# A routed feed-forward layer after a graph layer: the routing stage in another order, with a plain fp32 second product for the shared expert

## The chip, the cores and the metric

One Trainium2 chip, one of its cores. The time is device microseconds for the whole kernel, from three runs for the kernel before. The profile comes from one execution of its own. TensorE multiplies, VectorE and ScalarE work on rows of 128 partitions, GpSimd works on such rows too and issues the indirect writes, SyncE's queue issues the plain loads.

## The reference

64 graphs of 128 nodes with 128 features. Everything is fp32 at the door.

```python
# x, adj: (64, 128, 128)
x = x + adj @ (layernorm(x) @ weight) + bias
t = layernorm(x)
shared = gelu(t @ W1s + b1s) @ W2s + b2s                 # 128 -> 512 -> 128
rw = softmax(t @ Wr)                                     # 8 experts
topw, topi = top_k(rw, 2); topw /= topw.sum(-1)
h = gelu(einsum('bsd,edf->bsef', t, W1p) + b1p)
priv = einsum('bsef,efd->bsed', h, W2p) + b2p
routed = einsum('bsed,bse->bsd', priv, mask)             # mask holds topw at topi
x = x + shared + routed
```

## The kernel before

Three stages follow one another: routing, tiles, and the sum of parts.

**Routing stage.** The 64 graphs make 16 groups of four. A program of 20 steps and a few more runs on each engine, in which step i works on group i - lag for several lags at once (`steps(step, depth)`, `g[lag]`). For one group the way is: layer norm of x (`stats_of_x`, `moments_of_x`, `variances` on VectorE, `rstd` on GpSimd); the adjacency turned by TensorE (`turn_adj`) and copied by ScalarE with rstd as its scale (`copy_adjT`); `aggregate` and `graph_product` on TensorE; `add_graph` and the second norm (`stats_of_x2`, `moments_of_x2`, `variances`, rstd again, `normalize2`); the normalized rows as a high and a low fp16 half (`x_high` on ScalarE, `x_low` on VectorE), turned by TensorE and copied to `xT` by ScalarE. From `xT` come the router's logits, the two best experts (`top_values`, `top_indices`), the count of rows that go before (`count_before`), the row numbers (`row_numbers`), and GpSimd writes each row, with its weight and its number, to an expert's region in DRAM (`scatter`, L477): eight indirect writes of 128 rows for a group. One rstd instruction (L468) serves two norms, that of a new group and the second one of an older group, and it stands in GpSimd's own order among the writes.

**The shared expert** is computed in the same steps from `xT`: `up` (12 products a group), `gelu`, then the result as a high and a low fp16 half (`high` on ScalarE, `low` on VectorE), then `down` as three fp16 products for each pair of halves, 48 a group.

**The weights** of the nine experts (shared first) are loaded and split in the same stage: `shift_weights` (two fp32 products on TensorE), `sum_weights` (VectorE), `w1_high`, `w2_high` (ScalarE), `w1_low`, `w2_low` (VectorE). All nine are split in steps 0 to 7.

**Tile stage.** 71 tiles of 256 rows of one expert: load, turn, two layers in fp16 halves, indirect writes of the result (L494). It starts when all rows have landed and a table of tiles is made. **Sum of parts:** GpSimd and VectorE add the two parts of each row, ScalarE's queue stores.

Each engine runs its instructions in the order in which the program is written, and that order is a table by hand: the body of each `step` function with its `if i == ...` lines. Semaphores hold an instruction until what it needs is there. Row buffers (`row`, `slots`, `xT`) are two deep, by `g.slot`.

## Time and profile before

| what | us |
|---|---|
| time, median of three runs | 522.82 (522.32 to 524.28) |
| the profiled execution | 524.63 |
| its span, first to last instruction | 522.9 |
| routing stage, to the end of the last row write | 0 to 245.45 |
| tile stage, to the last of its result rows | about 248 to 487 |
| sum of parts | about 487 to 523 |

| engine | busy us | share of the span |
|---|---|---|
| TensorE | 413.9 | 79% |
| VectorE | 340.5 | 65% |
| ScalarE | 360.5 | 69% |
| GpSimd | 348.1 | 67% |

The shares are means over three stages with different limits. How to read the rows further down: a timeline row gives the start, the length, the engine, the line, the operation, what it writes and reads, how many instructions it stands for, and in brackets the idle time of its engine before it with what ended that. TensorE's products are pipelined, so a row's length holds the drain of its last product. In the trace GpSimd is POOL, VectorE is DVE, ScalarE is ACT, TensorE is PE.

### The profile page before, as it was taken

What the parts mean: (1) busy time and instruction counts of PE and PEld (TensorE: products, weight loads), DVE (VectorE), ACT (ScalarE), POOL (GpSimd) and SP (SyncE); (2) the same over time, 40 slices, a digit from 0 to 9 for tenths busy, and PEclk for the clock granted to TensorE, in tenths of its full rate; (3) what the DMA queues carried; (4) which work ended last, traced back from release to release, by engine and by line L of the source; (5) the groups of instructions that cost most, each with busy time, mean ns of one, the idle gap of its engine ahead of it and who ended that gap; (6) DMA issues with size and microseconds to landing.
All of it is one profiled execution on the core that took longest, in us unless ns stands there. A gap on an engine that the chain in (4) does not pass through costs nothing.

```text
span 522.9 us, 15797 instructions
## 1 busy us (share of the span) xinstructions
PE 413.9 (79%) x4593; PEld 326.6 (62%) x4594; DVE 340.5 (65%) x1125; ACT 360.5 (69%) x737; POOL 348.1 (67%) x407
## 2 busy tenths in 40 slices
PE   4886999787888788693799899999999999995000
PEld 1443566566666566463688788888888887884000
DVE  4498399787777777765466567677676766673232
ACT  2256578677676667661598899999999999894000
POOL 6026478888888877766077666777677776776555
PEclk9998699899898998888799999999999999999555
DMA  8749131222222411114355556666565655661899
GB/s 230 199 118 279 49 113 58 63 66 68 62 68 63 134 42 51 50 53 168 127 160 183 182 167 193 190 201 192 191 200 188 196 194 172 201 196 43 292 369 308
DMA packets 63764, 79.40 MB, mean 152 GB/s; under 512 B 8317, under 2 KB 43521, under 8 KB 63722
## 3 DMA queue, kind: packets, MB, share of 16 engines
q1 hardware_dynamic: 46634, 56.84, 34.3%
q0 software_dynamic: 8640, 17.84, 10.7%
q10 hardware_dynamic: 8448, 4.20, 2.7%
q8 instruction: 22, 0.36, 0.3%
q14 instruction: 20, 0.16, 0.1%
HBM read 31.56 MB, written 24.02 MB: 106 GB/s over the span
## 4 chain that ended last, share of the span: by engine, by line
POOL 31%; issue 23%; DVE 11%; DMA 8%; PE 7%; ACT 4%; SPq 3%; POOLq 1%; ACTq 0%; DVEq 0%
POOL routed_parts L494 13%; POOL routed_rows L477 11%; POOL rstd L468 4%; DMA part_t<-routed_parts 4%; PE banks L931 3%; DVE h L1217 3%; DMA rows<-routed_rows 3%; PE banks L946 3%; DVE xs L1120 2%; POOL meta L502 2%; ACT xT L599 2%; POOL part_t L509 1%; DVE x L1129 1%; DVE x L1095 1%; SPq L345 1%
## 5 line engine op out<-in xcount | busy, mean ns | idle before, releaser
L494 POOL DMA_INDIRECT routed_parts<-y,meta x142 | 139.2, 980 | 74.5 <-issue 50.5
L477 POOL DMA_INDIRECT routed_rows<-row,slots x128 | 133.5, 1043 | 45.6 <-issue 35.0
L1334 DVE SCALAR_TENSOR_TENSOR h<-h 128x512 f16<-128x512 f32 x142 | 99.2, 699 | 50.8 <-ACT h L687 45.9
L931 PE MATMUL banks<-xT,w 128*128 128x256 f16 x852 | 118.4, 276 | 3.6 <-ACT h L684 1.1
L946 PE MATMUL banks<-w_t,h 128*128 128x128 f16 x1704 | 106.9, 219 | 1.3 <-DVE h L1334 1.3
L946 PEld LDWEIGHTS banks<-w_t,h 128*128 128x128 f16 x1704 | 100.9, 98 | 3.5 <-DVE h L1334 1.5
L684 ACT ACTIVATE h<-banks 128x512 f32<-128x512 f32 x142 | 83.0, 585 | 23.2 <-PE banks L931 18.4
L687 ACT ACTIVATE h<-h 128x512 f16<-128x512 f32 x142 | 89.5, 630 | 5.0
L931 PEld LDWEIGHTS banks<-xT,w 128*128 x852 | 74.5, 99 | 19.8 <-issue 7.7
L548 ACT ACTIVATE h<-banks 128x512 f32<-128x512 f32 x64 | 37.8, 590 | 33.3 <-DVE h L1217 20.2
L775 PE MATMUL banks<-w,h 128*128 128x128 f16 x768 | 57.1, 235 | 0.0
L775 PEld LDWEIGHTS banks<-w,h 128*128 128x128 f16 x768 | 50.8, 107 | 8.1 <-DVE h L1217 2.3
L697 ACT ACTIVATE y<-y_b,meta 128x128 f32<-128x128 f32 x142 | 48.3, 387 | 4.1 <-DMA routed_parts<-y,meta 3.8
L756 PE MATMUL banks<-xT,w 128*128 128x512 f16 x192 | 50.5, 398 | 0.7 <-ACT h L548 0.7
L468 POOL TENSOR_TENSOR rstd<-veps,half_power 128x8 f32<-128x8 f32 (+1 forms) x18 | 29.1, 1619 | 28.9 <-DVE veps L1088 28.7
L1217 DVE SCALAR_TENSOR_TENSOR h<-h 128x512 f16<-128x512 f32 x64 | 43.7, 687 | 3.0 <-ACT h L557 3.0
L1344 DVE SCALAR_TENSOR_TENSOR y_b<-banks,w_t 128x256 f32<-128x256 f32 x71 | 30.2, 425 | 18.1 <-PE banks L946 16.5
L1120 DVE TENSOR_SCALAR xs<-x,mom,rstd 128x128 f32<-128x128 f32 x64 | 20.1, 379 | 32.7 <-POOL rstd L468 32.7
L557 ACT ACTIVATE h<-h 128x512 f16<-128x512 f32 x64 | 40.1, 626 | 1.5
L917 PE MATMUL banks<-ident,rows 128*128 128x128 f16 x284 | 28.3, 223 | 12.4 <-DMA rows<-routed_rows 12.4
L1330 DVE COPY xT<-banks 128x512 f16<-128x512 f16 x71 | 29.7, 419 | 11.7 <-PE banks L917 11.7
L917 PEld LDWEIGHTS banks<-ident,rows 128*128 128x128 f16 x284 | 20.7, 100 | 18.1 <-DMA rows<-routed_rows 9.9
(119 smaller groups left out, 508.9 us busy)
## 6 DMA issues: line engine op xcount, KB each, us to landing
w_t<-w SPq DMA_DIRECT2D x71, 320.0 KB
rows<-routed_rows SPq DMA_DIRECT2D x71, 130.0 KB
part_t<-routed_parts SPq DMA_DIRECT2D x32, 256.0 KB, 4.8
adj_t<-in_adj SPq DMA_DIRECT2D x16, 256.0 KB, 2.9
out<-x ACTq DMA_DIRECT2D x16, 256.0 KB, 5.7
routed_parts<-y,meta POOLq DMA_INDIRECT x142
w_in<-in_L_ffn_W1p SPq DMA_DIRECT2D x8, 256.0 KB
w_in<-in_L_ffn_W2p SPq DMA_DIRECT2D x8, 256.0 KB
```

Source lines behind the costliest of these rows:

```text
L468: pool.tensor_tensor(rstd[:, norms, :], veps[:, norms, :], half_power[:, norms, :], ALU.pow).then_inc(s_rstd, 1)
L477: pool.indirect_dma_start(routed, bass.IndirectOffsetOnAxis(ap=slots[:, g.slot, r, j:j + 1], axis=0), row[:, g.slot, j, r, :], None).then_ ...
L494: pool.indirect_dma_start(parts, bass.IndirectOffsetOnAxis(ap=meta32[:, t2.slot4, a, 1:2], axis=0), y[:, t2.slot, a, :], None).then_inc(s_ ...
L684: act.activation(h[:, u, :], banks[:, 4 + u, :], ACT.Gelu, scale=1.0 / (XS * WS)).then_inc(t_gelu, 1)
L687: act.activation(h16[:, t0.slot, 0, u, :], h[:, u, :], ACT.Copy, scale=HS).then_inc(t_hhi, 1)
L756: mm = pe.matmul(banks[:, 4 + u % 2, :], w16_at(SHARED * WSPAN, 0, a, u), xT[:, g.slot, b, :], start=m == 0, stop=m == 2)
L775: mm = pe.matmul(bank_y(0)[:, j * D:(j + 1) * D], h16[:, g.slot, b, u, j * NODES:(j + 1) * NODES], w16_at(SHARED * WSPAN, 1, a, u), start= ...
L917: mm = pe.transpose(bank_x[:, b, a * 128:(a + 1) * 128], rows16[:, t.slot4, a, b * D:(b + 1) * D], ident16[:, :])
L931: mm = pe.matmul(banks[:, 4 + u, v * TILE:(v + 1) * TILE], w16_at(at, 0, a, 2 * u + v), xT[:, t0.slot, b, 0:TILE], start=m == 0, stop=m == 2)
L946: mm = pe.matmul(bank[:, p * D:(p + 1) * D], h16[:, t1.slot, b, c // 2, at:at + 128], w2_t[:, t1.slot4, a * F + c * D:a * F + (c + 1) * D] ...
L1217: dve.scalar_tensor_tensor(out=h16[:, g.slot, 1, u, :], in0=h[:, u % 2, :], scalar=HS, in1=h16[:, g.slot, 0, u, :], op0=ALU.mult, op1=ALU. ...
L1334: dve.scalar_tensor_tensor(out=h16[:, t0.slot, 1, u, :], in0=h[:, u, :], scalar=HS, in1=h16[:, t0.slot, 0, u, :], op0=ALU.mult, op1=ALU.su ...
```

## The change

The routing stage gets new orders on all engines and some new forms.

- Weights: one expert is split per one or two steps, at steps 2, 4, 6, 7, 9, 11, 12, 14 and 16 (`WEIGHT_STEPS`), and loaded accordingly. The centering matrix holds the identity too, so the products give the shifted weights directly and `sum_weights` goes; the halves are taken from PSUM.
- The second norm of a group is finished within the step in which its graph result is added: `variances(i + 1)` and rstd of step i + 1 stand in step i. In step 2 group 0's logits, picks, counts and row numbers are taken in the same step.
- The shared expert: `gelu` writes fp32 (`h_s`), the second weight stays fp32 (`w2_s`), `down` is one fp32 product per graph and piece, 16 a group; `high` and `low` go. `up` and `down` come one step later than before.
- `row`, `slots` and `xT` are three deep (`g.slot3`). GpSimd writes the eight rows of one group in one step.
- The padding rows are filled after the first step's rstd; ScalarE does one gelu on zeros at the start.

```diff
+WEIGHT_STEPS = (2, 4, 6, 7, 9, 11, 12, 14, 16)
...
+        self.third, self.slot3 = number // 3, number % 3
...
-        row = sb("row", [128, 2, J, RANKS, ROW])
-        xT = sb("xT", [128, 2, 2, GT], F16)
+        row = sb("row", [128, 3, J, RANKS, ROW])
+        xT = sb("xT", [128, 3, 2, GT], F16)
...
+        h_s = sb("h_s", [128, 2, C, 512])
+        w2_s = sb("w2_s", [128, C, D])
...
             def load_weights(n):
 
-                wait(s_w1sum, n - 1)
-                wait(s_w2hi, n - 1)
-                wait(s_w2lo, n - 1)
+                wait(s_shift, n - 1)
+                wait(s_w2hi, n - 2)
+                wait(s_w2lo, n - 2)
...
             load_x(1)
+            load_adj(Group(1))
             load_weights(0)
-            load_adj(Group(1))
+            load_x(2)
+            load_adj(Group(2))
+            load_b2()
+            load_adj(Group(3))
             load_weights(1)
...
+            for n in range(4, GROUPS):
                 load_adj(Group(n))
+                if n == 5:
+                    load_x(4)
+                for m, i in enumerate(WEIGHT_STEPS[:-2]):
+                    if n == min(i + 4, GROUPS - 1):
+                        load_weights(m + 2)
...
             def step(i, g):
-                rstd_of_step(i)
-                scatter(g[4], 2)
-                scatter(g[4], 3)
-                scatter(g[3], 0)
-                scatter(g[3], 1)
-
-            steps(step, 4)
+                for j in range(J):
+                    if j == (3 if i == 3 else 0):
+                        rstd_of_step(i + 1)
+                    scatter(g[3], j)
+                if i == 0:
+                    make_padding()
+
+            rstd_of_step(0)
+            steps(step, 3)
...
                 wait(s_up, m)
-                wait(s_hlo, m - 2)
-                act.activation(h[:, u % 2, :], banks[:, 4 + u % 2, :], ACT.Gelu,
+                wait(s_down, g.number - 1)
+                act.activation(h_s[:, g.slot, u, :], banks[:, 4 + u % 2, :], ACT.Gelu,
                                scale=1.0 / (XS * WS)).then_inc(s_gelu, 1)
...
             def step(i, g):
...
+                gelu(g[4], 0)
                 if i == 2:
-                    w2_high(3)
-                copy_xT(g[2])
-                if i == 0:
-                    w2_high(0)
-                    w2_high(1)
+                    copy_xT(g[2])
                 copy_adjT(g[0])
...
+                if i - 1 in WEIGHT_STEPS:
+                    w1_high(WEIGHT_STEPS.index(i - 1))
+                if i != 2:
+                    copy_xT(g[2])
+                gelu(g[4], 1)
+                pack_rows(g[2])
+                row_ids(g[2])
+                gelu(g[4], 2)
+                gap_tanh(g[2])
+                copy_zT(g[0])
+                gelu(g[4], 3)
+                if i - 1 in WEIGHT_STEPS[1:]:
+                    w2_high(WEIGHT_STEPS.index(i - 1))
+                x_high(g[1])
...
-                pe.matmul(bank, minus_mean[:, :], w_in[:, n % 2, 0, :], start=True, stop=False)
+                pe.matmul(bank, centering[:, :], w_in[:, n % 2, 0, :], start=True, stop=False)
...
-                wait(s_hlo, g.number * C + u + 1)
-                for j in range(J):
-                    for a, b in PARTS:
-                        mm = pe.matmul(bank_y(0)[:, j * D:(j + 1) * D], h16[:, g.slot, b, u, j * NODES:(j + 1) * NODES],
-                                       w16_at(SHARED * WSPAN, 1, a, u), start=False, stop=u == C - 1,
-                                       skip_group_check=True)
+                wait(s_gelu, g.number * C + u + 1)
+                for j in range(J):
+                    mm = pe.matmul(bank_y(0)[:, j * D:(j + 1) * D], h_s[:, g.slot, u, j * NODES:(j + 1) * NODES],
+                                   w2_s[:, u, :], start=False, stop=u == C - 1, skip_group_check=True)
...
             def step(i, g):
-                up(g[4], 3)
-                up(g[3], 0)
                 if i == 2:
-                    shift_weights(3)
-                graph_product(g[1])
...
+                    turn_x_group(g[2])
+                    turn_adj(g[0])
+                    router_logits(g[2])
+                    graph_product(g[1])
+                    count_before(g[2])
+                else:
+                    up(g[4], 0)
+                    graph_product(g[1])
...
+                up(g[4], 3)
+                down(g[5], 2)
+                if i in WEIGHT_STEPS:
+                    shift_weights(WEIGHT_STEPS.index(i))
+                down(g[5], 3)
...
             def step(i, g):
                 ahead = Group(i + 1) if i + 1 < GROUPS else None
-                if i == 4:
-                    sum_weights(5)
-                top_values(g[3])
...
+                    add_graph(g[1])
+                    moments_of_x(ahead)
+                    stats_of_x2(g[1])
+                    if i != 3:
+                        places_of_picks(g[3])
+                    moments_of_x2(g[1])
+                    if i != 3:
+                        row_numbers(g[3])
+                    variances(i + 1)
...
+                    pick(g[2])
+                    normalize2(g[1])
+                    both_picks(g[2])
+                if i - 1 in WEIGHT_STEPS:
+                    w1_low(WEIGHT_STEPS.index(i - 1))
+                x_low(g[1])
```

How the order moves, at three places. GpSimd's first rows, before; rstd with 128x4 serves one norm, with 128x8 two, DMA is a row write:

```order
L455 MEMSET pad 128x3900
L457 IOTA pad 128x30
L468 TENSOR_TENSOR rstd<-veps,half_power 128x4 x2
L468 TENSOR_TENSOR rstd<-veps,half_power 128x8 x2
L477 DMA routed_rows<-row,slots 69376x130 x4
L468 TENSOR_TENSOR rstd<-veps,half_power 128x8
L477 DMA routed_rows<-row,slots 69376x130 x8
```

The same place on GpSimd now:

```order
L470 TENSOR_TENSOR rstd<-veps,half_power 128x4 x2
L457 MEMSET pad 128x3900
L459 IOTA pad 128x30
L470 TENSOR_TENSOR rstd<-veps,half_power 128x8 x2
L479 DMA routed_rows<-row,slots 69376x130 x6
L470 TENSOR_TENSOR rstd<-veps,half_power 128x8
L479 DMA routed_rows<-row,slots 69376x130 x2
L470 TENSOR_TENSOR rstd<-veps,half_power 128x8
L479 DMA routed_rows<-row,slots 69376x130 x8
```

The padding fill has moved behind two rstds, and six of group 0's eight writes stand ahead of the rstd of step 3, two behind it.

TensorE around the first shared product (three products of `up`, 128x512), before:

```order
L796 MATMUL banks<-adjT,x 128x128 x4
L853 MATMUL banks<-both,earlier 128x32
L854 MATMUL banks<-both,ones 128x32
L857 MATMUL banks<-both,ones 128x24
L857 MATMUL banks<-both,ones 128x16
L857 MATMUL banks<-both,ones 128x8
L756 MATMUL banks<-xT,w 128x512 x3
L808 MATMUL banks<-bias_rows,bias_gain 128x512
L812 MATMUL banks<-wg_centered,zT 128x128 x4
```

The same place on TensorE now, at the border of steps 3 and 4:

```order
L805 MATMUL banks<-wr,xT 128x8 x12
L761 MATMUL banks<-adjT,x 128x128 x4
L723 MATMUL banks<-xT,w 128x512 x3
L773 MATMUL banks<-bias_rows,bias_gain 128x512
L777 MATMUL banks<-wg_centered,zT 128x128 x4
L752 MATMUL banks<-ident,adj_t 128x128 x4
```

The first `up` (L756, now L723) stands ahead of the graph product in both; before it is group 0's in step 3, now in step 4.

TensorE in a later step, before, from the logits (L840) to the graph product of the next step; L775 is `down`:

```order
L840 MATMUL banks<-wr,xT 128x8 x12
L756 MATMUL banks<-xT,w 128x512 x6
L775 MATMUL banks<-w,h 128x128 x12
L796 MATMUL banks<-adjT,x 128x128 x4
L853 MATMUL banks<-both,earlier 128x32
L854 MATMUL banks<-both,ones 128x32
L857 MATMUL banks<-both,ones 128x24
L857 MATMUL banks<-both,ones 128x16
L857 MATMUL banks<-both,ones 128x8
L775 MATMUL banks<-w,h 128x128 x12
L756 MATMUL banks<-xT,w 128x512 x6
L808 MATMUL banks<-bias_rows,bias_gain 128x512
```

The same stretch on TensorE now, in a step with a weight; L741 is `down`, L701 and L702 are the weight's two products:

```order
L805 MATMUL banks<-wr,xT 128x8 x12
L723 MATMUL banks<-xT,w 128x512 x3
L741 MATMUL banks<-w_s,h_s 128x128 x4
L761 MATMUL banks<-adjT,x 128x128 x4
L723 MATMUL banks<-xT,w 128x512 x3
L741 MATMUL banks<-w_s,h_s 128x128 x4
L701 MATMUL banks<-w_in,centering 128x512
L702 MATMUL banks<-b_in,plus_mean 128x512
L741 MATMUL banks<-w_s,h_s 128x128 x4
L723 MATMUL banks<-xT,w 128x512 x3
L773 MATMUL banks<-bias_rows,bias_gain 128x512
```

Twelve fp16 products have become four fp32 ones each time, and the weight's pair stands between the last two pieces of `down`.

## Rows read from the trace of the kernel before

**Rows 1.** The page, part 4: the chain that ended last, its shares by line.

```profile
POOL routed_parts L494 13%; POOL routed_rows L477 11%; POOL rstd L468 4%; DMA part_t<-routed_parts 4%; PE banks L931 3%; DVE h L1217 3%; DMA rows<-routed_rows 3%; PE banks L946 3%; DVE xs L1120 2%; POOL meta L502 2%; ACT xT L599 2%; POOL part_t L509 1%; DVE x L1129 1%; DVE x L1095 1%; SPq L345 1%
```

**Rows 2.** GpSimd over time, one steady step: start, length, instruction, idle before it.

```profile
131.19 1.67 POOL L468 TENSOR_TENSOR rstd<-veps,half_power 128x8 f32<-128x8 f32 x1
133.06 1.09 POOL L477 DMA_INDIRECT routed_rows<-row,slots  x1 [0.20 <-issue]
...
143.52 1.67 POOL L468 TENSOR_TENSOR rstd<-veps,half_power 128x8 f32<-128x8 f32 x1
```

**Rows 3.** GpSimd over time, the start of the program.

```profile
4.67 3.34 POOL L455 MEMSET pad<- 128x3900 f32 x1
...
8.27 1.05 POOL L468 TENSOR_TENSOR rstd<-veps,half_power 128x4 f32<-128x4 f32 x1
...
27.37 1.64 POOL L468 TENSOR_TENSOR rstd<-veps,half_power 128x8 f32<-128x8 f32 x1 [12.23 <-DVE veps L1088]
...
41.64 1.20 POOL L477 DMA_INDIRECT routed_rows<-row,slots  x1 [3.32 <-DVE slots L1210]
...
47.25 2.04 POOL L468 TENSOR_TENSOR rstd<-veps,half_power 128x8 f32<-128x8 f32 x1 [0.63 <-DVE veps L1088]
...
58.34 1.15 POOL L477 DMA_INDIRECT routed_rows<-row,slots  x1 [3.95 <-DVE slots L1210]
...
67.15 2.25 POOL L468 TENSOR_TENSOR rstd<-veps,half_power 128x8 f32<-128x8 f32 x1 [3.88 <-DVE veps L1088]
```

**Rows 4.** GpSimd over time, the end of the routing stage.

```profile
204.90 1.04 POOL L468 TENSOR_TENSOR rstd<-veps,half_power 128x4 f32<-128x4 f32 x1
...
216.33 1.04 POOL L468 TENSOR_TENSOR rstd<-veps,half_power 128x4 f32<-128x4 f32 x1
...
226.00 0.97 POOL L477 DMA_INDIRECT routed_rows<-row,slots  x1 [1.77 <-issue]
...
244.49 0.96 POOL L477 DMA_INDIRECT routed_rows<-row,slots  x1 [0.30 <-issue]
```

**Rows 5.** VectorE over time, the start and one steady step.

```profile
5.11 2.93 DVE L1088 TENSOR_SCALAR veps<-mom 128x4 f32<-128x4 f32 x1
...
23.50 0.69 DVE L1095 TENSOR_TENSOR x<-banks,x 128x512 f32<-128x512 f32 x1 [4.61 <-PE banks L812]
...
26.04 0.69 DVE L1012 TENSOR_TENSOR w<-w_shift,w 128x512 f16<-128x512 f32 x1 [0.52 <-ACT w L540]
...
145.23 1.28 DVE L1120 TENSOR_SCALAR xs<-x,mom,rstd 128x128 f32<-128x128 f32 x4 [2.43 <-POOL rstd L468]
```

**Rows 6.** TensorE over time, the start.

```profile
9.17 2.08 PE L734 MATMUL banks<-w_in,minus_mean 128*128 128x512 f32 x2 [1.54 <-DMA w_in<-in_L_ffn_W2s]
...
18.09 2.08 PE L796 MATMUL banks<-adjT,x 128*128 128x128 f32 x8
...
28.08 1.10 PE L734 MATMUL banks<-w_in,minus_mean 128*128 128x512 f32 x2 [0.38 <-DVE w_shift L998]
...
30.16 0.39 PE L808 MATMUL banks<-bias_rows,bias_gain 64*128 64x512 f16 x1
```

**Rows 7.** TensorE over time, two steady steps.

```profile
144.13 1.46 PE L756 MATMUL banks<-xT,w 128*128 128x512 f16 x6
...
145.84 1.16 PE L812 MATMUL banks<-wg_centered,zT 128*128 128x128 f32 x8
...
148.78 0.61 PE L826 MATMUL banks<-ident,x 128*128 128x128 f16 x8 [1.35 <-issue]
...
149.64 1.51 PE L775 MATMUL banks<-w,h 128*128 128x128 f16 x24
...
151.73 0.46 PE L840 MATMUL banks<-wr,xT 128*128 128x8 f16 x12 [0.57 <-ACT xT L599]
...
155.75 1.46 PE L756 MATMUL banks<-xT,w 128*128 128x512 f16 x6
...
161.11 1.01 PE L826 MATMUL banks<-ident,x 128*128 128x128 f16 x8 [2.06 <-issue]
```

More of the change, by code:

```diff
@@ L200, in build @@
         s_adj_in = [sem(f"adj_loaded{n}") for n in range(2)]
-        s_scattered = [sem(f"rows_scattered{n}") for n in range(2)]
+        s_scattered = [sem(f"rows_scattered{n}") for n in range(3)]
         s_spare, s_padded = sem("spare_written"), sem("padding_written")
@@ L359, in _ @@
                 load_w2(Tile(0, n), slice(n, n + 1))
-            for n in range(2):
-                sp.wait_ge(s_scattered[n], 16 * J * RANKS * GROUPS // 2)
+            for n in range(3):
+                sp.wait_ge(s_scattered[n], 16 * J * RANKS * ((GROUPS + 2 - n) // 3))
             sp.wait_ge(s_padded, 16 * EXPERTS)
@@ L589, in row_ids @@
                     return
-                wait(s_scattered[g.slot], g.half * (16 * J * RANKS))
-                act.activation(row32[:, g.slot, :, :, D + 1], row_id[:, g.graphs, :], ACT.Copy).then_inc(s_dest, 1)
+                wait(s_scattered[g.slot3], g.third * (16 * J * RANKS))
+                act.activation(row32[:, g.slot3, :, :, D + 1], row_id[:, g.graphs, :], ACT.Copy).then_inc(s_dest, 1)
             def copy_xT(g):
@@ L613, in pack_rows @@
                 wait(s_lo, g.done)
-                wait(s_scattered[g.slot], g.half * (16 * J * RANKS))
-                act.activation(row[:, g.slot, :, :, 0:D],
+                wait(s_scattered[g.slot3], g.third * (16 * J * RANKS))
+                act.activation(row[:, g.slot3, :, :, 0:D],
                                x16[:, :, :].bitcast(F32).rearrange("p j (r d) -> p j r d", r=1).to_broadcast(
@@ L1160, in router_weights @@
                 wait(s_tanh, g.done)
-                wait(s_scattered[g.slot], g.half * (16 * J * RANKS))
+                wait(s_scattered[g.slot3], g.third * (16 * J * RANKS))
                 for r in range(RANKS):
-                    last = dve.tensor_scalar(row[:, g.slot, :, r, D], half_tanh[:, :], 0.5 - r, 0.5,
+                    last = dve.tensor_scalar(row[:, g.slot3, :, r, D], half_tanh[:, :], 0.5 - r, 0.5,
                                              ALU.mult, ALU.add)
@@ L1207, in row_numbers @@
                 wait(s_place_of, g.done)
-                wait(s_scattered[g.slot], g.half * (16 * J * RANKS))
+                wait(s_scattered[g.slot3], g.third * (16 * J * RANKS))
                 with nc.allow_low_precision(reason="one row number of those summed is not zero"):
-                    dve.tensor_reduce(slots[:, g.slot, :, :], place_of[:, :, :, :], AX.X,
+                    dve.tensor_reduce(slots[:, g.slot3, :, :], place_of[:, :, :, :], AX.X,
                                       ALU.add).then_inc(s_slots, 1)
-            def low(g, u):
-                if not g:
-                    return
-                wait(s_hhi, g.number * C + u + 1)
-                dve.scalar_tensor_tensor(out=h16[:, g.slot, 1, u, :], in0=h[:, u % 2, :], scalar=HS,
-                                         in1=h16[:, g.slot, 0, u, :], op0=ALU.mult,
-                                         op1=ALU.subtract).then_inc(s_hlo, 1)
             def add_shared(g):
@@ L1319, in step @@
-                if i == 18:
-                    make_table()
-                low(g[3], 0)
-            steps(step, 5)
+            stats_of_x(Group(0))
+            moments_of_x(Group(0))
+            variances(0)
+            steps(step, 6)
             def tile_step(tx, t0, t1, t2):
```

323 lines of the change are left out of this document (93 added, 230 removed).

## The prediction

> **What bounds the kernel now.** I read the chain of waits by line first [rows 1]. The two costliest entries are GpSimd's row writes: L494 in the tile stage, which the change leaves alone, and L477 in the routing stage, which it reschedules. So the question is whether GpSimd sets the routing stage, and from when to when. GpSimd over time answers it. In the steady stage one rstd and eight row writes repeat from 131.19 to 143.52, 12.33 us a step, and in front of the writes stand only 0.20 to 0.30 us of issue [rows 2, 4]. GpSimd waits for nobody there; work taken off the other engines is worth nothing in these steps. Its start is different [rows 3]: the first row write comes at 41.64, and afterwards GpSimd still idles 0.63, 3.95 and 3.88 us for VectorE before the steady stage begins with the rstd at 67.15. At the other end [rows 4] the last write starts at 244.49 and ends at 245.45, with one more hole of 1.77 (1.47 beyond the issue time). After that come the landing of the rows and the tile stage, which I take as unchanged. So there are two quantities to predict: how early GpSimd gets its first rows, and whether anything makes it wait later.
>
> **The change, part by part.** GpSimd's own work stays: 128 row writes, the same rstds. What moves is what feeds it.
>
> *The start.* VectorE adds the first graph product at 23.50 and rstd follows at 27.37 [rows 3, 5]. TensorE shows why so late: from 9.17 it does four weight products and reaches the first aggregate at 18.09 only [rows 6]. These leave the start, apart from one pair in step 2. Then TensorE turns the first adjacency at about 6.9 (after two small constant products), ScalarE copies it with rstd, and the aggregate can begin at about 9.2, 8.9 us earlier. The rstd that precedes this copy waits today until 8.27 for the pad fill, 3.34 us from 4.67; the fill now stands behind the second rstd, and VectorE's variance, 2.93 us long beside the fill, is short again [rows 3, 5].
>
> VectorE's variance lasts as long as the fill beside it lets it [rows 3, 5]. The Trainium skill (SBUF — State Buffer, Who interferes with whom) has the two engines share one port pair as an exclusive lock in some VectorE modes, and the row agrees; by the rule the moved fill, at about 9.2 to 12.5, could hold the small constant operations before the first graph product and cost up to 0.6 us, by the order of the rows nothing.
>
> From aggregate to rstd before: 27.37 - 18.09 = 9.28, of which a weight operation on VectorE and its wait are 0.69 + 0.52 and their handing over some 0.3 [rows 3, 5, 6]: 7.8 remain, so the third rstd starts at 9.2 + 7.8 = 17.0 instead of 27.37.
>
> From there to the fourth rstd lies a step that now also carries group 0's whole way to its row numbers. From an rstd to the turned rows are 148.78 - 143.52 = 5.26, to the logits 151.73 - 143.52 = 8.21 [rows 2, 7]. Logits 0.46, the next graph product at 1.16 plus 0.3 for its bias (an estimate: one of the six products that took 1.46 at 144.13, rounded up), add to rstd 3.87 [rows 3, 5, 7]. Sum 8.2 + 0.5 + 1.5 + 3.9 = 14.1, less 0.4 of queueing that these spans still hold: fourth rstd at 17.0 + 13.7 = 30.7. The low clock is a bound here: eight fp32 records take 2.08 at 18.09 and 1.16 at 145.84 [rows 6, 7], the two levels of 1.2 and 2.4 GHz; the thinner start may stay at the lower one for longer, which I leave at the middle and put at 1.5 us either way. rstd with its handing over takes 133.06 - 131.19 = 1.87 [rows 2], so the first row write starts at 32.6, 9 us before today's 41.64.
>
> *Steps 3 and 4.* GpSimd then writes six rows (7.9 us) and does the rstd of step 3 at 40.5, has two writes left until about 45, and needs the next rstd. That one comes late: the first shared product now heads TensorE's step 4 and waits for the low half of the shared first weight, which VectorE makes behind the normalization, which waits for the rstd at 40.5. Chain: rstd 1.9, normalization 1.28, low half 0.69, three products 0.73 (half of 1.46), graph product 1.5, add to rstd 3.87 less the 1.5 of weight work = 2.4 [rows 3, 5, 7]: 8.5, so rstd at 49.0. GpSimd idles some 4 us once: a new wait, about as long as one of the two old ones.
>
> *The steady steps and the end.* From 49.0: eleven steps of 12.33 are 135.6 [rows 2]; two steps with the short rstd are 2 x 11.43 = 22.9; the last sixteen writes at 1.32 (fourteen intervals between 226.00 and 244.49) are 21.1 [rows 4]. Sum 179.6; the last write ends at 228.6 instead of 245.45, so 16.9 us earlier.
>
> *Does anything else become late?* VectorE loses the four low halves of each step and ScalarE the four high ones, both idle beside GpSimd. TensorE gains work. Today 24 fp16 products take 1.51, so 48 take 3.0 [rows 7]; the new 16 fp32 products take 4.6 by L812's four at 1.16, and 4.2 by the weight pair, whose two fp32 products of 512 columns are eight times 128 columns in 30.16 - 28.08 = 2.08 [rows 6, 7]. I take the middle of 1.2 and 1.6 more, 1.4. The Trainium skill (FP8 and Floating Point Precision, its part on true FP32) speaks against the form itself: four passes for each product where the fp16 halves need three. At 1.51 / 24 a pass that makes an estimate of 4.0, near the rows, and by it the new work would be 1.0 more. TensorE's step from 144.13 to 155.75 is 11.62 with waits of 1.35 and 0.57 in it, so 9.7 of own work; new 11.1. With a weight pair of 2.08 a step holds 13.2, 0.9 over GpSimd's step; the others stay 1.2 under. Seven of the twelve steps 5 to 16 hold a pair, the others give the time back: 0 us as value. Nor does the loop through TensorE close too late: turned rows come 5.3 after an rstd, 11.1 to 13.2 later TensorE is past the next graph product, 2.4 more on VectorE make 18.8 to 20.9, and the rstd that needs this is due two steps after the first, at 24.7. Worst bound: own work is all of GpSimd's step but the waits, 12.33 - 1.92 = 10.4, and 1.6 more, so 12.0 and 14.1: 7 x 1.8 less 5 x 0.3 = 11 us. The third row buffer takes away waits of which today's GpSimd shows none: 0. Weights are loaded one by one later, and their loads are asked for more than half a step ahead of use: 0; the cover gone, a load would add some 3 us once.
>
> *Sum.* The profiled execution took 524.63 (span 522.9 and 1.7 around it); less 16.9 is 507.7. The median of the runs shown is 1.8 lower, so 505.9; I forecast 506. Own range: 501 (full clock at the start, the idle of step 4 gone: 16.9 + 1.5 + 4) to 517 (TensorE's worst bound).
>
> **Rivals.**
> *TensorE sets the step (slower).* If its waits stay in addition to the longer work, steps are 11.1 + 1.9 = 13.0 and 15.1 with a pair. 5 x 0.7 + 7 x 2.8 = 23 us more: 529. The copy of the turned rows now stands behind the copy of the adjacency on ScalarE, which could make 540. For it: after an idle of 2.06 the eight turns took 1.01 instead of 0.61 [rows 7], so a wait can make the work behind it slower too. Against: today's waits are for an rstd that GpSimd delays, and shrink when TensorE comes late. It decides from a mean step above 12.33 + 16.9/12 = 13.7.
> *The start does not come forward.* If loads or constants, not weight products, hold the first aggregate, the first write stays at 41.64 and the end is 41.64 + 228.6 - 32.6 = 237.6: 7.8 gained, 515. For it: the first input rows and constants do arrive in the same microseconds as weights. Against: four weight products of 2.08 fill 8.3 of the 8.9 us ahead of the aggregate [rows 6].
> *The routing stage's end is set elsewhere.* If the tile stage waits for the late weight splits or the table, the gain is given back: 523. Against: the last split falls in step 18 with sixteen writes still to go.
>
> **How the numbers follow.** Forecast 0.74, start not forward 0.09, end set elsewhere 0.06, TensorE 0.11. 0.5% or 2.6 us is about what a measurement of this kernel can tell from no change. Faster: 0.74 + 0.09 = 0.83; within: 0.06; slower: 0.11. The range 499 to 518 holds the first two cases, with 2 us below for cheaper steps; 529 and 523 stay out.
>
> **What would show it.** First row write near 32.6; an idle of some 4 us before the rstd ahead of group 1's rows; then 12.3 us between rstds with only issue time before the writes, in weight steps too; last write ending near 229; from there to the end the same time as before. Wrong if rstds of weight steps lie 13 us or more apart with GpSimd waiting for VectorE's variance, or if the first write stays near 41.

## The result and the profile after

The changed kernel takes 504.54 us (median of four runs, 503.39 to 505.74) beside 523.55 us of the kernel before: ratio 0.9623, 95% interval 0.9578 to 0.9669. The forecast was 506. The profiled execution took 505.74 us with a span of 504.0, against 524.63 and 522.9. The ratios here and below leave out runs in a slower state of the chip, whose times are some per cent longer: one run of the kernel with late weights alone (519.6 us) and two of the kernel before.

The page of the kernel after, its row writes in part 5 (count, then busy sum and mean in ns, then idle before) and its chain by line in part 4, which answers to [rows 1]:

```profile
L479 POOL DMA_INDIRECT routed_rows<-row,slots x128 | 126.3, 987 | 37.4 <-issue 33.8
...
POOL routed_parts L498 13%; PE banks L741 7%; POOL routed_rows L479 7%; PE banks L723 6%; DMA part_t<-routed_parts 4%; DMA rows<-routed_rows 3%; PE banks L777 3%; PE banks L889 2%; PE banks L761 2%; POOL meta L506 2%; PE banks L702 2%; PE banks L701 2%; POOL rstd L470 2%; SPq L342 1%; POOL part_t L513 1%
```

Row writes hold 7% of the chain instead of 11%, and TensorE's lines of the routing stage (L741, L723) now stand in it. The 128 writes last 126.3 us; the page of before has 133.5 for them. The forecast did not hold that.

GpSimd over time, after, the start, the step with the forecast wait, and the end (it answers to [rows 3, 4]):

```profile
5.33 1.05 POOL L470 TENSOR_TENSOR rstd<-veps,half_power 128x4 f32<-128x4 f32 x1 [0.33 <-DVE veps L1030]
...
16.54 1.64 POOL L470 TENSOR_TENSOR rstd<-veps,half_power 128x8 f32<-128x8 f32 x1 [3.23 <-DVE veps L1030]
28.49 1.64 POOL L470 TENSOR_TENSOR rstd<-veps,half_power 128x8 f32<-128x8 f32 x1 [10.32 <-DVE veps L1030]
30.32 1.25 POOL L479 DMA_INDIRECT routed_rows<-row,slots  x1 [0.19 <-issue]
...
48.17 1.67 POOL L470 TENSOR_TENSOR rstd<-veps,half_power 128x8 f32<-128x8 f32 x1 [6.08 <-DVE veps L1030]
...
98.88 1.67 POOL L470 TENSOR_TENSOR rstd<-veps,half_power 128x8 f32<-128x8 f32 x1 [2.95 <-DVE veps L1030]
...
134.88 1.67 POOL L470 TENSOR_TENSOR rstd<-veps,half_power 128x8 f32<-128x8 f32 x1
146.69 1.67 POOL L470 TENSOR_TENSOR rstd<-veps,half_power 128x8 f32<-128x8 f32 x1
159.73 1.67 POOL L470 TENSOR_TENSOR rstd<-veps,half_power 128x8 f32<-128x8 f32 x1 [1.25 <-DVE veps L1030]
...
226.28 0.95 POOL L479 DMA_INDIRECT routed_rows<-row,slots  x1 [0.30 <-issue]
```

The first row write starts at 30.32 instead of 41.64, the wait of step 4 is there (6.08), and the last write ends at 226.28 + 0.95 = 227.23 instead of 245.45, 18.2 us earlier. From there to the end of the span are 276.8 us, before 277.45. So the routing stage carries 18.2 of the 18.9 us between the two profiled executions.

Two readings differ from the forecast. Steps without a wait last 11.8 to 12.2 us, the one shown 146.69 - 134.88 = 11.81, instead of 12.33. And two rstds wait 2.95 and 1.25 us for VectorE's variance (veps), in steps that were forecast to hold only issue time.

### The profile page after: what moved, and what is told of

Its sections match the earlier page's. It is cut to its first block, busy times and chain, and to the rows that moved or that the text cites. A ratio compares the mean times of both kernels' runs of the same rounds, so it can differ in the third digit from the quotient of the medians.

```text
span 504.0 us, 15115 instructions
## 1 busy us (share of the span) xinstructions
PE 419.4 (83%) x4337; PEld 339.9 (67%) x4338; DVE 300.6 (60%) x1049; ACT 323.9 (64%) x672; POOL 341.8 (68%) x409
## 4 chain that ended last, share of the span: by engine, by line
PE 31%; POOL 26%; issue 21%; DMA 8%; SPq 4%; ACT 3%; DVE 2%; POOLq 1%; ACTq 0%; DVEq 0%
POOL routed_parts L498 13%; PE banks L741 7%; POOL routed_rows L479 7%; PE banks L723 6%; DMA part_t<-routed_parts 4%; DMA rows<-routed_rows 3%; PE banks L777 3%; PE banks L889 2%; PE banks L761 2%; POOL meta L506 2%; PE banks L702 2%; PE banks L701 2%; POOL rstd L470 2%; SPq L342 1%; POOL part_t L513 1%
## 5 line engine op out<-in xcount | busy, mean ns | idle before, releaser
L479 POOL DMA_INDIRECT routed_rows<-row,slots x128 | 126.3, 987 | 37.4 <-issue 33.8
L1233 DVE SCALAR_TENSOR_TENSOR h<-h 128x512 f16<-128x512 f32 x142 | 99.2, 699 | 50.0 <-ACT h L654 47.8
L651 ACT ACTIVATE h<-banks 128x512 f32<-128x512 f32 x142 | 83.1, 585 | 26.1 <-PE banks L889 22.4
L654 ACT ACTIVATE h<-h 128x512 f16<-128x512 f32 x142 | 89.5, 630 | 5.0
L741 PEld LDWEIGHTS banks<-w_s,h_s 128*128 128x128 f32 x512 | 64.9, 195 | 14.0 <-issue 9.7
L741 PE MATMUL banks<-w_s,h_s 128*128 128x128 f32 x512 | 69.6, 284 | 0.0
L552 ACT ACTIVATE h_s<-banks 128x512 f32<-128x512 f32 x64 | 38.9, 608 | 40.8 <-PE banks L723 40.1
L723 PE MATMUL banks<-xT,w 128*128 128x512 f16 x192 | 53.5, 390 | 4.9 <-DVE w L954 4.9
L579 ACT ACTIVATE adjT<-banks,rstd 128x128 f32<-128x128 f32 x64 | 18.2, 368 | 26.3 <-PE banks L752 26.3
L513 POOL TENSOR_TENSOR part_t<-part_t 128x512 f32<-128x512 f32 x16 | 21.7, 1359 | 14.5 <-DMA part_t<-routed_parts 14.4
```

What stands on the lines that cost most here:

```text
L479: pool.indirect_dma_start(routed, bass.IndirectOffsetOnAxis(ap=slots[:, g.slot3, r, j:j + 1], axis=0), row[:, g.slot3, j, r, :], None).the ...
L552: act.activation(h_s[:, g.slot, u, :], banks[:, 4 + u % 2, :], ACT.Gelu, scale=1.0 / (XS * WS)).then_inc(s_gelu, 1)
L651: act.activation(h[:, u, :], banks[:, 4 + u, :], ACT.Gelu, scale=1.0 / (XS * WS)).then_inc(t_gelu, 1)
L654: act.activation(h16[:, t0.slot, 0, u, :], h[:, u, :], ACT.Copy, scale=HS).then_inc(t_hhi, 1)
L723: mm = pe.matmul(banks[:, 4 + u % 2, :], w16_at(SHARED * WSPAN, 0, a, u), xT[:, g.slot3, b, :], start=m == 0, stop=m == 2)
L741: mm = pe.matmul(bank_y(0)[:, j * D:(j + 1) * D], h_s[:, g.slot, u, j * NODES:(j + 1) * NODES], w2_s[:, u, :], start=False, stop=u == C - ...
```

## Theories and experiments

*Theory.* (1) The start comes forward because the weight products left it, and that is most of the gain. (2) The step got shorter because a row write is held while VectorE runs an operation with two inputs in SBUF, and the change moves or removes those operations. (3) The two waits come from weight pairs in two steps running (6 and 7, 11 and 12): the pair of the second step waits until VectorE has taken the previous weight's low half out of bank 7, TensorE idles, and its clock falls. *Rivals.* The shorter step comes from the lighter TensorE or VectorE programs or from the third row buffer; the longer fp32 product, not the clock, makes TensorE late.

Where (2) and (3) were read: VectorE and GpSimd in a step before, then the same place after.

```profile
148.00 0.68 DVE L1129 SCALAR_TENSOR_TENSOR x<-xs,x 128x512 f16<-128x512 f32 x1
...
148.08 1.43 POOL L477 DMA_INDIRECT routed_rows<-row,slots  x1 [0.30 <-DVE row L1163]
```

```profile
138.55 0.69 DVE L1071 SCALAR_TENSOR_TENSOR x<-xs,x 128x512 f16<-128x512 f32 x1 [0.69 <-ACT x L562]
...
138.14 0.96 POOL L479 DMA_INDIRECT routed_rows<-row,slots  x1 [0.31 <-DVE xs L1062]
139.40 0.96 POOL L479 DMA_INDIRECT routed_rows<-row,slots  x1 [0.30 <-issue]
```

Before, the third write of a step starts while the residual operation runs (the one that makes the low half of the normalized rows), and it takes 1.43 instead of 0.96: it ends at 149.51, 0.83 after that operation's end. After, the same operation starts inside a write that had begun already, and both writes take 0.96. Most other long writes follow the same sum; in the kernel after, one that starts at 210.55, inside an operation that ends at 211.25, lasts 1.53, to 212.08. The Trainium skill (SBUF — State Buffer, Who interferes with whom) says that a VectorE instruction with two SBUF inputs contends with a GpSimd instruction that reads SBUF; these rows agree. The Trainium skill infers in the same section that descriptor generation on GpSimd is not held by such an instruction; these indirect writes go from 0.96 to 1.43 us all the same, and the measurement decides.

TensorE after, steps 6 and 7:

```profile
87.79 1.95 PE L701 MATMUL banks<-w_in,centering 128*128 128x512 f32 x2 [2.06 <-DVE w L954]
89.67 2.07 PE L702 MATMUL banks<-b_in,plus_mean 1*128 1x512 f32 x2
91.67 2.08 PE L741 MATMUL banks<-w_s,h_s 128*128 128x128 f32 x8
...
98.25 1.16 PE L741 MATMUL banks<-w_s,h_s 128*128 128x128 f32 x8
```

After an idle of 2.06 us for the low half (L954), four shared products (eight records) take 2.08, later 1.16.

### Late weights alone

The kernel before, with experts 1 to 8 split three steps later on all engines and loaded later; all else as before. Two places of many:

```diff
-                if i == 0:
+                if i == 3:
                     shift_weights(1)
...
-                if i == 2:
+                if i == 5:
                     shift_weights(4)
```

> The kernel before with the split of weights 1 to 8 three steps later, their loads moved along; one part of the change alone, the rest as before (second norm, two-deep buffers, fp16 halves of the shared expert). Theory (the weight products hold the start): the first aggregate starts near 12 instead of 18.09, the first row write 6 to 9 us before 41.64, and of this 4 to 9 us arrive at the end: 515 to 519. Rival (the second norm within a step brings the start forward, the weights do not): first write near 41, time within 1 us of 523.

Measured: 514.79 us (511.14 to 519.6), ratio 0.9811, 0.9727 to 0.9895. TensorE's first aggregate and GpSimd:

```profile
12.81 2.08 PE L802 MATMUL banks<-adjT,x 128*128 128x128 f32 x8
...
34.92 1.20 POOL L480 DMA_INDIRECT routed_rows<-row,slots  x1 [2.97 <-DVE slots L1217]
...
144.39 1.67 POOL L471 TENSOR_TENSOR rstd<-veps,half_power 128x8 f32<-128x8 f32 x1
156.71 1.67 POOL L471 TENSOR_TENSOR rstd<-veps,half_power 128x8 f32<-128x8 f32 x1
```

About half of the gain (1.9% of 3.8% by the ratios) comes from the weights' place alone, and the last write ends at 235.18, 10.3 of the 18.2 us earlier. So theory 1 has the cause right and its "most of the gain" too high for the weights by themselves. The aggregate starts at 12.81 instead of 18.09 and the first write moves to 34.92. The other 4.6 us to 30.32 were not taken apart in full: 2.2 of them are the fill, by a run further down; the first weight's pair, which still stands at the start here, and the new order of the first steps are left for the rest. While the weights are split, the old order's steps take 12.5 to 14.4 us; afterwards they are 12.33 again, and its 128 writes take 137.1 us. So late weights don't shorten the step.

### The shorter step: extra operations on VectorE

The kernel after, in steps 5 to 15 with four operations of two SBUF inputs more, and as a control twelve statistics of one input, both on data that nothing uses.

```diff
+                if 5 <= i < 16:
+                    more_work(i - 5)
```

> The changed kernel with four more VectorE operations in steps 5 to 15, each 512 columns with two inputs from SBUF, the form of the low halves, results unused; 0.6 us each, 2.4 a step. Theory (a row write that begins while VectorE runs an operation with two SBUF inputs waits for its end: it ends 0.83 us after that operation instead of 0.96 after its own start): about two writes a step are hit, writes of 1.2 to 1.5 us appear in each of the eleven steps, and the sum of the row writes grows by 3 to 6 us from 126.3. Rival (the long writes of the kernel before have another cause, such as the transfers or instruction loading): the sum of the writes stays within 1 us of 126.3.

> The control: the changed kernel with twelve more VectorE statistics of 128 columns in steps 5 to 15, one input from SBUF each, 2.4 us a step in all, results unused. Both: VectorE is as much busier as in the run with two inputs. Theory (only two SBUF inputs hold a row write): the sum of the writes stays within 1 us of 126.3. Rival (any busy VectorE slows them): it grows as in that run.

The page of the two, part 5, two inputs first:

```profile
L480 POOL DMA_INDIRECT routed_rows<-row,slots x128 | 129.7, 1013 | 37.4 <-issue 35.3
```

```profile
L480 POOL DMA_INDIRECT routed_rows<-row,slots x128 | 127.0, 992 | 37.4 <-issue 35.6
```

Row writes: 126.3 in the kernel after, 129.7 with two-input work, 127.0 with one-input work of about the same length (2.48 and 2.41 us a step). The last write ends 2.2 us later with two inputs than with one. Longer writes had been expected in each of the eleven steps; the added operations make them in seven: six of 1.17 or 1.18 us, and one that alone is about half of the 2.7 us between the two sums:

```profile
188.94 2.38 POOL L480 DMA_INDIRECT routed_rows<-row,slots  x1 [0.30 <-issue]
```

This one starts inside the second of the four operations and ends 0.83 after the last of them. In the other four steps the writes start ahead of the operations or near the end of one and stay at 0.95 to 0.98.

Times 505.42 (502.84 to 506.84) and 504.56 (502.48 to 506.09): the difference at the medians, 0.9 us, is inside the scatter, so only the trace tells the two apart. The control's 0.7 comes where its work pushes the normal two-input operation (L1072) onto a write's start. Theory 2 stands for the hold itself, with about the size that the before trace asks for: eight steps from 98.76 to 185.06 hold a third write of 1.43 or 1.44, 0.47 over the undisturbed one, of the 0.5 us by which the step shown above is shorter.

### One fp16 product instead of the fp32 product

The kernel after with the shared second product as one fp16 product (256 records instead of 512); the low halves' part of the result is left out.

```diff
-        h_s = sb("h_s", [128, 2, C, 512])
+        h_s = sb("h_s", [128, 2, C, 512], F16)
+        w2_h = sb("w2_h", [128, C, D], F16)
...
-                                   w2_s[:, u, :], start=False, stop=u == C - 1, skip_group_check=True)
+                                   w2_h[:, u, :], start=False, stop=u == C - 1, skip_group_check=True)
```

> The changed kernel with the shared expert's second product in one fp16 product instead of one fp32 product; the low halves are left out, so its result is less exact. TensorE loses about 2.9 us of work in each step. Theory (GpSimd sets the steps, TensorE's heavier product is hidden but for the holes after two weight steps running): GpSimd's full steps stay at 11.8 to 12.2, the holes shrink, the kernel gains 1 to 4 us. Rival (the fp32 form sets the steps): each step gets shorter, 10 us or more gained.

Measured: 506.86 us (505.71 to 508.04), ratio 0.9671, 0.962 to 0.9723; the expected gain of 1 to 4 us did not come. Each engine's busy time in the middle of the routing stage, after and then this kernel (the columns are PE, PEld, DVE, ACT, POOL, then granted clock, DMA share, GB/s):

```profile
110.00:170.00 60.00, 59.20 (x456) 42.60 (x454) 39.67 (x225) 35.27 (x75) 47.33 (x45) 0.97 0.30 89
```

```profile
110.00:170.00 60.00, 47.58 (x380) 29.09 (x379) 38.26 (x220) 35.56 (x76) 46.64 (x45) 0.94 0.30 89
```

TensorE is busy 59.2 of 60 us after the change, which looks like a bound and is none: with 11.6 us of it removed the undisturbed steps stay at 11.8 us and the last write ends at 226.88. In those steps, from 112 to 146, TensorE is now busy 27.39 of 34 us at a granted clock of 1.00. What is taken off TensorE turns into idle: it waits 4.46 us in step 7 instead of 2.06, and the rstds behind the pairs still wait 2.62 and 1.93.

### Pairs apart, low half early, both

```diff
-WEIGHT_STEPS = (2, 4, 6, 7, 9, 11, 12, 14, 16)
+WEIGHT_STEPS = (2, 4, 6, 8, 10, 12, 14, 16, 18)
```

```diff
+                    if i == 3:
+                        w1_low(0)
                     pick(g[2])
                     normalize2(g[1])
                     both_picks(g[2])
-                if i - 1 in WEIGHT_STEPS:
+                if i != 3 and i - 1 in WEIGHT_STEPS:
                     w1_low(WEIGHT_STEPS.index(i - 1))
```

> The changed kernel with the weight pairs at steps 2, 4, 6, 8, 10, 12, 14, 16, 18, never in two steps running; nothing else. Theory (the two holes of GpSimd at 98.88 and 159.73 come from the bank: the pair of step 7 and of step 12 waits for the low half of the weight of the step before, TensorE idles 2.06 us and then runs at the lower clock): both holes go, the last row write ends about 3.6 us earlier, near 223.6, and the kernel takes about 501. Rival (TensorE's work alone, fp32 second product and weight pair together, is too long for GpSimd's step): holes stay in steps with a pair, the time stays within 1 us of 504.5.

> The changed kernel with the low half of the shared first weight made before the picks and the normalization of step 3 instead of behind them; nothing else. Theory (that low half holds the first shared product and with it the graph product, the hole of 6.08 us before the rstd at 48.17): TensorE starts the product near 37, the rstd comes 2.5 to 3.5 us earlier, near 45, and the kernel takes about 501.5. Rival (the graph product waits for something else, the copied zT or the slow clock): the rstd stays near 48 and the time at 504.5.

> Both edits together: pairs never in two steps running, and the low half of the shared first weight before the picks. Theory: the gains add, 3.6 + 3 us, about 498; GpSimd waits for VectorE only before its first rows and once, about 3 us, before group 1's. Rival (TensorE's work is what counts, so the earlier start is lost again in the weight steps): 501 to 504.

Measured: pairs apart 502.34 us (500.63 to 503.54), ratio 0.9605, 0.9545 to 0.9664; low half early 500.57 (499.05 to 501.81), 0.9557, 0.9497 to 0.9618; both 498.08 (496.85 to 499.42), 0.952, 0.9475 to 0.9565. Both together is the fastest kernel here, and its interval lies below that of the kernel after; those of either edit alone overlap with it. GpSimd with pairs apart, then with both:

```profile
84.20 1.67 POOL L470 TENSOR_TENSOR rstd<-veps,half_power 128x8 f32<-128x8 f32 x1
96.02 1.67 POOL L470 TENSOR_TENSOR rstd<-veps,half_power 128x8 f32<-128x8 f32 x1
107.84 1.67 POOL L470 TENSOR_TENSOR rstd<-veps,half_power 128x8 f32<-128x8 f32 x1
```

```profile
37.58 1.68 POOL L470 TENSOR_TENSOR rstd<-veps,half_power 128x8 f32<-128x8 f32 x1
45.41 1.67 POOL L470 TENSOR_TENSOR rstd<-veps,half_power 128x8 f32<-128x8 f32 x1 [3.61 <-DVE veps L1030]
57.23 1.67 POOL L470 TENSOR_TENSOR rstd<-veps,half_power 128x8 f32<-128x8 f32 x1
```

With pairs apart every step from 72.37 to 178.81 is 11.82 to 11.84 us and both waits are gone. With the low half early the step from the rstd of step 3 to that of step 4 takes 7.83 instead of 48.17 - 37.93 = 10.24 us. That the shared product waits for the low half was forecast; that 2.4 us of this step can be ordered away, with 3.6 us of the wait left, is what the run adds.

### The same kernels again: is it the idle or the clock?

Two more executions of the kernel after, and one more with pairs apart (no edit). At one execution each there is no ratio; their times were 500.63, 504.52 and 502.15 us.

> This is the changed kernel once more, for another profiled execution of it. Theory (the holes of GpSimd behind the weight pairs in two steps running come from TensorE's clock): TensorE's idle of 2.06 us ahead of the second pair's first product is there in every execution, since the order makes it; where the granted clock behind it is at the 1.2 GHz level (two products of 128x512 in 1.95 us), GpSimd has a hole of 1.2 to 3 us some 10 us later, and where it stays at the 2.4 GHz level (1.10 us), there is none. So this execution shows either both or neither, at each of the two places. Rival (the idle alone makes the hole): the holes of 2.95 and 1.25 us stand here again, whatever the clock.

> As the run before it: a third profiled execution of the changed kernel. Theory: hole and low clock appear together, place by place, or neither does. Rival: the holes of 2.95 and 1.25 us are there at either clock.

> The changed kernel with the nine weight pairs in every second step from step 2 to step 18, for a second execution. Theory: with the pairs apart TensorE has no idle of 2 us in steps 5 to 16, so its clock stays up there in every execution and GpSimd has no hole over 1 us from the rstd of step 5 on, as in the first execution. Rival (the holes come and go by chance, wherever the pairs stand): one or more holes of 1.2 to 3 us here.

TensorE, in stretches behind the second pair of steps 6 and 7 (columns as above): after, after again, after a third time; then, with the same idle of 2.06 us, the kernel of the next section but without a fall of the clock.

```profile
90.00:94.00 4.00, 4.00 (x12) 2.16 (x12) 0.22 (x1) 0.00 (x0) 3.08 (x4) 0.50 0.17 55
```

```profile
90.00:94.00 4.00, 4.00 (x18) 2.39 (x18) 1.47 (x6) 0.60 (x1) 3.06 (x4) 0.61 0.16 50
```

```profile
90.00:94.00 4.00, 4.00 (x13) 2.21 (x12) 1.35 (x5) 0.07 (x1) 3.09 (x4) 0.50 0.16 51
```

```profile
90.00:94.00 4.00, 4.00 (x17) 1.70 (x16) 1.72 (x7) 0.29 (x1) 3.09 (x4) 1.00 0.17 54
```

The column before the last two is the granted clock. Where it is 0.50 (the 1.2 GHz level), GpSimd's wait behind it is 2.95 and 2.82 us; at 0.61 it is 1.26; at 1.00 there is none. At the second place (steps 11 and 12) only the first execution has a wait, 1.25, and only there the clock fell (0.73 from 154 to 158, 1.00 in the other two). So wait and low clock appear together, place by place, and the idle alone makes no wait: theory 3 with its clock stands. One part of its wording fell. At the second place TensorE idles only 0.78 to 0.81 us, not 2.06. And the fall need not come right behind the idle: at the first place in the second execution, and at the second place in the first, the weight's first product still ran at the 2.4 GHz level (1.10 us) and the clock fell behind it. With pairs apart no wait came in either execution.

From the rstd of step 4 to the end of the last write:

| kernel | us | waits over 1 us behind the pairs |
|---|---|---|
| after | 179.06 | 2.95, 1.25 |
| after, third time | 177.25 | 2.82 |
| after, again | 175.29 | 1.26 |
| pairs apart, both times | 174.44, 174.47 | none |
| pad filled first | 174.61 | none |

### The padding filled first, and row buffers two deep

```diff
-                if i == 0:
-                    make_padding()
...
+            make_padding()
             rstd_of_step(0)
```

> The changed kernel with the padding fill back in front of the first rstd; nothing else. Theory (the fill holds GpSimd and VectorE's first variance, 3.34 us, and the first copy of the adjacency waits for the rstd): the first rstd starts at about 8.5 instead of 5.33, the first aggregate 2 us later than 8.62, the first row write near 32, the kernel about 1.5 to 2.5 us slower, 506.5. Rival (the start has slack elsewhere, the fill fits in it): first write at 30.3, time unchanged.

Measured: 506.56 us (503.3 to 507.91), ratio 0.9677, 0.9625 to 0.9729. GpSimd:

```profile
30.75 1.64 POOL L470 TENSOR_TENSOR rstd<-veps,half_power 128x8 f32<-128x8 f32 x1 [10.31 <-DVE veps L1029]
```

The fourth rstd comes at 30.75 instead of 28.49 and that of step 4 at 50.36 instead of 48.17. So moving the fill is worth 2.2 us at the start of the program. In this profiled execution TensorE's clock did not fall behind the pairs, and its last write ends at 224.97 all the same; the medians differ by 2.0 us the expected way, but the two intervals overlap.

The last run is the kernel after with `row` and `slots` two deep again.

```diff
-                        routed, bass.IndirectOffsetOnAxis(ap=slots[:, g.slot3, r, j:j + 1], axis=0),
-                        row[:, g.slot3, j, r, :], None).then_inc(s_scattered[g.slot3], 16)
+                        routed, bass.IndirectOffsetOnAxis(ap=slots[:, g.slot2, r, j:j + 1], axis=0),
+                        row[:, g.slot2, j, r, :], None).then_inc(s_scattered[g.slot2], 16)
```

> This kernel is the changed one with the row and slots buffers two deep again, as before the change, and the normalized rows kept three deep. Theory (the third buffer is worth nothing): a row of step s is written by VectorE only after GpSimd has long finished the writes of step s-2, so the time stays at 504.5 us within 1.5 us, the steps at 11.8 to 12.2 us and the last row write at 226.3 us within 0.5 us. Rival (the third buffer lets VectorE run ahead and so carries part of the shorter step): steps of 12.0 us or more all through, the last row write at 228 to 231 us, and the kernel at 506 to 509 us.

Measured: 503.85 us (502.42 to 504.85), ratio 0.9594, 0.951 to 0.9678. Its steps lie 11.8 to 12.2 us apart, so the third buffer carries nothing of the shorter step, as forecast. GpSimd has no wait behind the pairs, and its last write ends at 223.87, earlier than expected. But the expected reason, that a row's buffer is free long before it is needed, does not hold. ScalarE's waits in this kernel (in all, times, longest) and one of GpSimd's writes:

```profile
ACT row L612 <- DMA routed_rows<-row,slots: 41.5, 13, 6.0
```

```profile
204.66 0.97 POOL L480 DMA_INDIRECT routed_rows<-row,slots  x1 [1.88 <-issue]
```

ScalarE, which fills the buffer, waits 41.5 us for rows to land, where the kernel after has no such wait. GpSimd mostly does not feel it. Ahead of its 114th write, though, it idles 1.88 us (1.58 beyond issue), as the kernel before does at the same write (1.77 at 226.00 [rows 4]); no kernel here with three buffers does. From the rstd of step 4 to the end of the last write this kernel takes 175.64 us, 1.0 to 1.2 more than the kernels without waits in the table. So the third buffer may be worth about 1 us there; the trace does not name what ends that idle, and the time of the kernel is the same within the scatter. Why TensorE's idle in step 7 is 0.82 us here instead of 2.06 was not followed.

## Why the prediction was right, and where it was not

The time and its sign came out as forecast, 506.0 against 504.54. The steps, one by one:

| step of the forecast | forecast | measured |
|---|---|---|
| first aggregate on TensorE | 9.2 | 8.62 |
| third rstd | 17.0 | 16.54 |
| fourth rstd | 30.7 | 28.49 |
| first row write | 32.6 | 30.32 |
| rstd of step 3 | 40.5 | 37.93 |
| wait ahead of the next rstd | about 4 | 6.08 |
| that rstd | 49.0 | 48.17 |
| step without a wait | 12.33 | 11.8 to 12.2 |
| from that rstd to the end of the last write | 179.6 | 179.06 |
| end of the last write | 228.6 | 227.23 |
| from there to the end of the span | 277.45 | 276.8 |

**The start.** The mechanism held: with the weight products gone the aggregate runs as soon as the copied adjacency is there, in the first row below. Weights alone gave about half of the gain. The term for the step between third and fourth rstd was too large, 13.7 against 28.49 - 16.54 = 11.95. TensorE's trace names the part:

```profile
8.62 2.08 PE L761 MATMUL banks<-adjT,x 128*128 128x128 f32 x8 [1.23 <-ACT adjT L579]
...
20.81 1.01 PE L791 MATMUL banks<-ident,x 128*128 128x128 f16 x8 [2.65 <-ACT x L562]
...
22.94 0.48 PE L805 MATMUL banks<-wr,xT 128*128 128x8 f16 x12 [0.26 <-ACT xT L595]
```

The turned rows come 20.81 - 16.54 = 4.27 after the rstd and the logits 6.40, where 5.26 and 8.21 had been taken from a steady step [rows 2, 7], whose queues are longer. Of the moved fill's 0 to 0.6 us on VectorE nothing is seen: while it runs, from 9.68 to 13.03, VectorE mostly waits for input rows.

**The wait of step 4.** Right in place and cause, 2 us too short. The low half ends 3.6 us after the rstd, as forecast (3.9). What was mis-sized is TensorE's part behind it:

```profile
41.66 1.44 PE L723 MATMUL banks<-xT,w 128*128 128x512 f16 x3 [4.88 <-DVE w L954]
43.03 0.60 PE L773 MATMUL banks<-bias_rows,bias_gain 64*128 64x512 f16 x1
43.56 2.07 PE L777 MATMUL banks<-wg_centered,zT 128*128 128x128 f32 x8
```

After 4.88 us of idle three products take 1.44 instead of 0.73, and the graph product's eight records 2.07 instead of 1.16: both at the 1.2 GHz level (granted clock 0.50 from 42 to 45), 1.6 us together.

**The steady steps: this is the step that failed.** The forecast read 12.33 us as GpSimd's own time, because only issue time stood in front of the writes, and concluded that "work taken off the other engines is worth nothing in these steps". But an engine that waits for nobody can still be slowed inside an instruction: 0.47 us of each step was the third write, held by VectorE. The row for it was in the trace (1.43 among writes of 0.96); [rows 2] shows only the first write of the step. The Trainium skill's rule on two inputs in SBUF (SBUF — State Buffer, Who interferes with whom) stands beside the one that the forecast used for the fill, and was not held against the row writes. Of VectorE's two-input operations in that step only this one counted for much: those for the low halves at 149.93 and 151.43 start inside writes, which take 0.96 all the same. So by the trace it is the residual operation's new moment, not the low halves that are gone, that gives the 0.47; moving it alone was not tried.

**TensorE's "0 us as value".** That the steps without a pair "give the time back" held where pairs stand alone: with pairs apart no step is longer. It failed for pairs in steps running, where the bank is not free and the clock may fall: 4.2 us of waits in the first execution, 2.8 and 1.3 in the others. The forecast's own sign of being wrong, rstds 13 us or more apart with GpSimd waiting for the variance, came in two of the seven steps with a pair: 14.74 and 13.04 us. The price of the fp32 products was right (16 products are four rows of 1.05 to 1.16, 4.2 to 4.6), and it decides nothing.

**The sum.** Its last stretch, 179.6 against 179.06, looks exact and is not: without the waits it is 174.4 (pairs apart), so 5.2 us of shorter steps and 4.6 us of waits and what goes with them nearly cancel. With 0.8 at the start that makes the 1.4 us between 228.6 and 227.23. The mean of the eleven steps, 12.32 beside the forecast 12.33, is luck for the same reason.

**The rivals.** TensorE does not set the step, though it is busy 59.2 of 60 us, and the mean step is below the 13.7 us from which that rival was to hold; its mechanism, a wait that makes the products behind it slower too, is the one that made the two waits, at 4.2 of the 23 us that it was priced at. The start came forward, and the tile stage began earlier by as much as the rows ended or a little more: GpSimd's first work on a tile's rows starts at 231.54 instead of 250.55.

What stays open: how much of the shorter step the residual operation's new place gives when it is moved alone; what GpSimd's idle ahead of the 114th write waits for with two buffers; why the same idle is followed by a fall of the clock in some executions and not in others; and the length from the last write to the end, which lies between 275.6 and 279.2 us over these kernels though none of them touches it, and which is a large part of the scatter of a time.

## What to carry to other kernels

An engine with no waits in front of its instructions is not yet at its own speed: compare the lengths of equal instructions within a step, and look at what runs beside the long ones. A busy share near the full span is no proof of a bound; take work off that engine and see whether the steps move. When two terms of a forecast are each left at nothing, ask whether they would have opposite signs, since a right total then says little on either.

## What the hardware showed beyond the forecast

- A GpSimd row write that starts while VectorE runs an operation with two inputs in SBUF ends 0.83 us after the end of that operation: 1.43 us instead of 0.96 at 148.08 before, 1.53 at 210.55 after. Four such operations more in each of eleven steps added 3.4 us to 126.3 us of writes, one-input work of the same length 0.7. The sum has exceptions: before, a write at 43.14, 0.03 us behind such an operation's start, takes 0.96; with four operations in a row, the write at 188.94 lasts to 0.83 after the last of them.
- TensorE's granted clock fell to the 1.2 GHz level behind an idle of 2.06 to 2.08 us in three executions of one program (0.50, 0.61 and 0.50 in the stretch from 90 to 94), and stayed at the 2.4 GHz level (1.00) behind the same idle in the kernel with the fill first. The one program has steps of 13.1 and 14.7 us at the same place, where the kernel with the fill first has 11.8.
